# Low one-hot rows on ScalarE, earlier loads and a new order of the work in a graph layer with a gated feed-forward layer

**Profile.** One profiled execution on the slowest core, in us unless ns is written; L12 is line 12 of the kernel. 1 busy time (PEld: TensorE's weight loads), 2 busy tenths in 40 slices (PEclk: granted clock), 3 DMA queues, 4 the chain that ended last, 5 costly groups with the idle time before them and its releaser, 6 DMA issues.

```text
span 428.7 us, 7573 instructions
## 1 busy us (share of the span) xinstructions
PE 374.7 (87%) x2385; PEld 292.6 (68%) x2385; DVE 251.7 (59%) x998; ACT 153.6 (36%) x326; POOL 304.5 (71%) x312
## 2 busy tenths in 40 slices
PE   5998669399999999999999999998979869678885
PEld 3887437278877989677778877776857555455663
DVE  6689989689426999744158946324344352432542
ACT  3575326122312644132126443321343423234531
POOL 7777877777777787777777877777777777777000
PEclk9999888779999999999999999999998988969968
DMA  6986577444445434343433243434334343433100
GB/s 203 356 248 210 140 198 220 105 89 108 106 112 127 100 90 113 98 124 112 124 105 104 86 126 112 124 107 130 105 99 127 107 128 105 128 107 107 40 2 24
DMA packets 51203, 53.12 MB, mean 124 GB/s; under 512 B 29518, under 2 KB 41306, under 8 KB 51162
## 3 DMA queue, kind: packets, MB, share of 16 engines
q0 software_dynamic: 14400, 39.34, 31.6%
q1 hardware_dynamic: 32794, 9.73, 9.7%
q10 hardware_dynamic: 3968, 3.54, 2.5%
HBM read 46.10 MB, written 6.48 MB: 123 GB/s over the span
## 4 chain that ended last, share of the span: by engine, by line
POOL 53%; PE 18%; issue 17%; DVE 6%; ACT 3%; DMA 2%; SPq 0%; POOLq 0%; DVEq 0%; ACTq 0%
POOL rows L804 51%; PE hid_ps L1181 4%; POOL rows L788 2%; PE window_ps L1081 2%; PE tok_ps L1230 2%; PE agg_ps L1117 2%; PE build_ps L1026 1%; DMA x_sb<-in_x 1%; PE tok_ps L1228 1%; PE mid_ps L1167 1%; DVE stats L1319 1%; DVE row_stats L1455 1%; PE agg_ps L1026 1%; PE hid_ps L1190 1%; PE hid_ps L1194 1%
## 5 line engine op out<-in xcount | busy, mean ns | idle before, releaser
L804 POOL DMA_INDIRECT rows<-normalised_rows,src_all x264 | 264.8, 1003 | 80.4 <-issue 80.4
L1145 PE MATMUL agg_ps<-xn_all,dense 128*128 128x256 f32 (+1 forms) x300 | 70.5, 381 | 0.0
L1145 PEld LDWEIGHTS agg_ps<-xn_all,dense 128*128 128x128 f32 (+1 forms) x300 | 55.0, 188 | 9.5 <-issue 2.1
L1181 PE MATMUL hid_ps<-xt,ew_sb 128*128 128x256 f32 (+3 forms) x224 | 48.3, 362 | 1.1 <-ACT h L943 1.1
L943 ACT ACTIVATE h<-hid_ps,b_sb 128x256 f32<-128x256 f32 (+3 forms) x84 | 32.7, 442 | 45.5 <-PE hid_ps L1181 45.4
L1081 PE MATMUL window_ps<-rows,select 128*32 128x256 f32 x600 | 41.8, 404 | 6.2 <-DMA rows<-normalised_rows,src_all 3.9
L788 POOL DMA_INDIRECT rows<-in_x,src_first x36 | 37.2, 1034 | 11.0 <-issue 10.4
L1181 PEld LDWEIGHTS hid_ps<-xt,ew_sb 128*128 128x128 f32 x224 | 38.9, 194 | 7.4 <-issue 2.3
L1081 PEld LDWEIGHTS window_ps<-rows,select 128*32 128x32 f32 x600 | 18.9, 115 | 23.6 <-issue 12.4
L889 ACT ACTIVATE windows<-window_ps 128x256 f32<-128x256 f32 (+1 forms) x26 | 9.9, 382 | 63.7 <-PE window_ps L1081 63.7
L1513 DVE TENSOR_TENSOR select<-slots,rel 128x384 f32<-128x384 f32 (+1 forms) x26 | 14.0, 540 | 29.5 <-PE window_ps L1081 29.2
(11 more groups left out here) (171 smaller groups left out, 585.7 us busy)
## 6 DMA issues: line engine op xcount, KB each, us to landing
rows<-normalised_rows,src_all POOLq DMA_INDIRECT x264, 2.8
x_sb<-in_x SPq DMA_DIRECT2D x6, 512.0 KB, 9.4
normalised_rows<-xn_all ACTq DMA_DIRECT2D x6, 512.0 KB
out<-y SPq DMA_DIRECT2D x10, 256.0 KB
records<-in_rec SPq DMA_DIRECT2D x156, 1.5 KB
rows<-in_x,src_first POOLq DMA_INDIRECT x36, 3.0
ew_sb<-in_ew SPq DMA_DIRECT2D x1, 512.0 KB
x_sb<-in_x SPq DMA_DIRECT2D x2, 256.0 KB
```

The source lines that it names most:

```text
L804: pool.indirect_dma_start(rows[:, b % RING * BATCH + pos, :], None, table[:, :], bass.IndirectOffsetOnAxis(ap=src_all[:, c:c + 1], axis=0) ...
L1145: last = pe.matmul(dense_ps[0:r, t * D:(t + 1) * D], dense[:, h, t * P:t * P + r], xn_all[:, h, :], start=(h == 0 and t == 0), stop=(h == ...
L1181: last = pe.matmul(by_half(u.hid_ps[b % 2])[:, m % 2, 0:tok], w, u.xt[:, k, 0:tok], start=(k == 0), stop=(k == KD - 1))
```

**Old kernel.**

| | us |
|---|---|
| median of 3 executions | 434.5 |
| lowest and highest | 431.06 and 434.59 |
| the profiled execution | 430.46 |
| its span in the profile | 428.7 |

**Reference program.**

```python
x = x + gnn(layernorm(x), src, dst, edge_weight, W, b)      # x: (3125, 256) f32, 50000 edges
x = x + ffn(layernorm(x)[None], ...)[0]

def gnn(features, edge_src, edge_dst, edge_weight, W, b):    # edge_dst is sorted
    msgs = features[edge_src] * edge_weight[:, None]
    agg = segment_sum(msgs, edge_dst, num_segments=3125)
    return einsum('ni,oi->no', agg, W) + b

def ffn(x, ...):
    # shared: 256 -> 256 -> 128 -> 256, relu between
    # 4 experts: 256 -> 128 -> 64 -> 256, relu between
    gates = softmax(x @ gW + gb); topv, topi = top_k(gates, 2); topw = softmax(topv)
    return shared(x) + sum(topw * experts(x)[topi])
```

**Modification.** The low one-hot rows leave DVE's `onehots` and are made by ScalarE in a new function `low_halves`: for each of the four windows of a group one activation gives |lo - iota|, and one more over all four gives relu(1 - that). TensorE's `build_group` waits for both engines. SyncE issues the second block of edge records together with the first, ahead of its wait for the table, and the weights of the feed-forward part straight after the graph layer's bias. `schedule()` no longer decides when a unit opens: the units come in a given list (the same order as before), up to five are open where there were three, the ranks of all steps are new, some durations too, and its model of the time knows ScalarE's table loads and a slower TensorE after idle time. Two groups of low rows are made ahead of the scheduled list. The semaphores of the general path are shared with others.

```diff
-OPEN, BANKS = 3, 2
-NEAR, BEHIND, HURRY, FIRST = .05, .5, 4.0, 1
-BUILD, MULT, LATE = .4, 7, 25
-EARLY = 2
-STATS_BEHIND = 1
+BANKS = 2
+EARLY, FORE = 2, 2
+STATS_BEHIND = 3
+UNIT_ORDER = "G0 G1 G2 D0 G3 G4 D1 G5 G6 D2 G7 G8 G9 G10"
+RANKS = {"open": 5, "near": 0.05, "behind": 0.43, "dve_behind": 0.54, "act_behind": 0.06,
+         "hurry": 4.0, "batch": 0.2, "rawturn": 1.47, "rawlin": -4.37, "merge": -0.19,
+         "windows": 2.71, "built": 1.1, "rowstd": 2.13, "rawxt": 3.77, "rawout": 0.0, "low": 5.73,
+         "select": 5.01, "select_late": 7.38, "place": 3.85, "records": 5.05, "onehot": 2.5,
+         "rowstats": 1.63, "rowshifts": 1.29}
+BUILD_RANKS = (2.36, 3.49, -1.36)
+MULT_RANKS = (5.22, 1.41, 8.05)
+GATHER_US = 1.285
+COLD_AFTER, COLD = 1.9, 3.5
+TABLE_OF = {"std": "std", "rowstd": "std", "ex": "ex", "gex": "ex"}
+TABLE_LOAD = 1.35
...
-    free = {"pe": 36.5, "act": 38.5, "dve": 40.0, "sp": 39.0}
+    free = {"pe": 38.5, "act": 40.6, "dve": 42.0, "sp": 53.0}
...
-            ("act", "std", 1.6, lambda: needs(of("residual"))),
+            ("act", "std", 0.3, lambda: needs(of("residual"))),
...
+            i = nxt["low"]
+            if i < len(GROUPS):
+                offer(needs(at("build", i - RING) if i >= RING else 0.0, at("records", block_of(*GROUPS[i]))),
+                      RANKS["low"], ("low", i), 1.75)
...
-                      5, ("onehot", i), 1.55)
+                      RANKS["onehot"], ("onehot", i), 1.0)
...
-    while any(waiting.values()) or open_units or nxt["store"] < len(units):
-        if len(open_units) < OPEN:
-            ready = [(can_open(waiting[kind][0]), kind) for kind in "DG" if waiting[kind]]
-            ready = [(t + (LATE if kind == "D" else 0.0), kind) for t, kind in ready
-                     if t is not None and t <= min(free[e] for e in ("pe", "act", "dve")) + 1.0]
-            if ready:
-                u = waiting[min(ready)[1]].pop(0)
-                units.append(u)
-                open_units.append(u)
-                left[u] = unit_steps(u)
+    while waiting or open_units or nxt["store"] < len(units):
+        while waiting and len(open_units) < RANKS["open"]:
+            u = waiting.pop(0)
+            units.append(u)
+            open_units.append(u)
+            left[u] = unit_steps(u)
...
-            load_records(0)
+            for i in range(FORE):
+                load_records(i)
             sp.wait_ge(s_table, 16 * len(groups))
             load_linear()
+            load_weights()
+            load_shifted()
             for name, what in ORDER["sp"]:
                 if name == "load":
                     load_records(what)
-                    if what == 1:
-                        load_weights()
-                        load_shifted()
...
+            def low_halves(k):
+
+                v, g = GROUPS[k]
+                n = min(GROUP, WINDOWS[v] - g * GROUP)
+                at = REC0[v] + g * GROUP
+                if k >= RING:
+                    act.wait_ge(s_built, k - RING + 1)
+                act.wait_ge(s_parts, block_of(v, g) + 1)
+                for j in range(n):
+                    last = act.activation(low_1h[:, k % RING, j, :], iota[:, 0:P], ACT.Abs, scale=-1.0,
+                                          bias=lo_f[:, at + j:at + j + 1])
+                last.then_inc(s_away, 1)
+                act.wait_ge(s_away, k + 1)
+                act.activation(low_1h[:, k % RING, 0:n, :], low_1h[:, k % RING, 0:n, :], ACT.Relu,
+                               scale=-1.0, bias=1.0).then_inc(s_low, 1)
...
+            for k in range(EARLY):
+                low_halves(k)
...
                 pe.wait_ge(s_onehot, k + 1)
+                pe.wait_ge(s_low, k + 1)
...
-                node, high, low = node_1h[:, r, 0:n, :], high_1h[:, r, 0:n, :], low_1h[:, r, 0:n, :]
+                node, high = node_1h[:, r, 0:n, :], high_1h[:, r, 0:n, :]
...
-                dve.tensor_tensor(low, iota[:, 0:P].unsqueeze(1).to_broadcast([P, n, P]),
-                                  lo_f[:, c].unsqueeze(2).to_broadcast([P, n, P]), ALU.is_equal)
```

More of the change, by code:

```diff
@@ L140, in block_of @@
     return [(w, t0 // BLOCK) for w, t0, _ in BLOCKS].index((v, g * GROUP // BLOCK))
-OPEN, BANKS = 3, 2
-NEAR, BEHIND, HURRY, FIRST = .05, .5, 4.0, 1
-BUILD, MULT, LATE = .4, 7, 25
-EARLY = 2
-STATS_BEHIND = 1
+BANKS = 2
[13 more added lines that the diff above has]
+TABLE_LOAD = 1.35
 def schedule():
     lag = {"pe": 0.35, "act": 0.12, "dve": 0.12, "sp": 2.2}
-    free = {"pe": 36.5, "act": 38.5, "dve": 40.0, "sp": 39.0}
+    free = {"pe": 38.5, "act": 40.6, "dve": 42.0, "sp": 53.0}
     order = {e: [] for e in free}
-    done, units, left = {("load", 0): 26.0, ("records", 0): 33.5, ("select", 0): 38.0, ("place", 0): 38.5}, [], {}
+    held, cold = "std", 0.0
+    done, units, left = {("load", 0): 26.0, ("load", 1): 40.0, ("records", 0): 33.5, ("select", 0): 38.0, ("place", 0): 38.5}, [], {}
     done.update({("begin", v): 28.5 for v in range(1, len(DENSE))})
     done.update({("onehot", k): 35.0 + 1.5 * k for k in range(EARLY)})
+    done.update({("low", k): 36.0 + 2.5 * k for k in range(EARLY)})
     open_units = []
-    waiting = {"G": list(GATHERED), "D": list(DENSE)}
-    nxt = {"batch": 0, "windows": 0, "select": 1, "place": 1, "build": 0, "built": 0, "onehot": EARLY,
-           "records": 1, "mult": 0, "load": 1, "store": 0, "rowstats": 1, "rowstd": 1, "rowshifts": 1,
+    named = {f"{u.kind}{u.i}": u for u in GATHERED + DENSE}
+    waiting = [named[name] for name in UNIT_ORDER.split()]
+    nxt = {"batch": 0, "windows": 0, "select": 1, "place": 1, "build": 0, "built": 0, "onehot": EARLY, "low": EARLY,
+           "records": 1, "mult": 0, "load": FORE, "store": 0, "rowstats": 1, "rowstd": 1, "rowshifts": 1,
            "rawturn": 0, "rawxt": 0, "rawlin": 0, "rawout": 0}
@@ L181, in land @@
                     return None
-                gathered[b] = max(before, freed) + 1.305 * batch_size(b)
+                gathered[b] = max(before, freed) + GATHER_US * batch_size(b)
         return gathered[b]
@@ L225, in unit_steps @@
             ("dve", "route", 0.6, lambda: None if of("l1a") is None else of("l1a") - 1.85 * half),
-            ("act", "ex", 1.5, lambda: needs(of("route"))),
+            ("act", "ex", 0.25, lambda: needs(of("route"))),
             ("dve", "rank", 1.75, lambda: needs(of("ex"))),
@@ L258, in fixed @@
                 row = land(b) and land(b) + 2.8
-                offer(needs(at("select", b), row, at("windows", b - 1) if b else 0.0), FIRST, ("batch", b), 1.6)
+                offer(needs(at("select", b), row, at("windows", b - 1) if b else 0.0), RANKS["batch"], ("batch", b), 1.6)
             if k < len(GROUPS):
                 v, _ = GROUPS[k]
-                offer(needs(at("onehot", k), at("built", k - BANKS) if k >= BANKS else 0.0,
-                            at("residual", DENSE[v - 1]) if v and k % BANKS else 0.0), BUILD, ("build", k), 1.1)
+                offer(needs(at("onehot", k), at("low", k), at("built", k - BANKS) if k >= BANKS else 0.0,
+                            at("residual", DENSE[v - 1]) if v and k % BANKS else 0.0), BUILD_RANKS[v], ("build", k), .27 * min(GROUP, WINDOWS[v] - GROUPS[k][1] * GROUP))
             if nxt["mult"] < len(mults):
@@ L266, in fixed @@
                 offer(needs(at("built", last_build[v]), at("residual", DENSE[v - 1]) if v else 0.0),
-                      MULT, ("mult", v, h), 0.865 * DENSE[v].tok / PAIR)
+                      MULT_RANKS[v], ("mult", v, h), 0.433 * DENSE[v].T)
             r = nxt["rawturn"]
             if r < RAW_BATCHES:
-                offer(needs(at("windows", r), at("rawout", r - 1) if r else 0.0), -2, ("rawturn", r), 0.3)
+                offer(needs(at("windows", r), at("rawout", r - 1) if r else 0.0), RANKS["rawturn"], ("rawturn", r), 0.3)
             r = nxt["rawlin"]
             if r < RAW_BATCHES:
-                offer(at("rawxt", r), -2, ("rawlin", r), 0.85)
+                offer(at("rawxt", r), RANKS["rawlin"], ("rawlin", r), 0.85)
         if engine == "act":
@@ L277, in fixed @@
                 late = [at("merge", u) for u in users_of(i - KEEP)] if i >= KEEP else []
-                offer(needs(at("batch", i), *late), 2, ("windows", i), 0.4)
+                offer(needs(at("batch", i), *late), RANKS["windows"], ("windows", i), 0.4)
             i = nxt["built"]
@@ L282, in fixed @@
                 offer(needs(at("build", i), at("mult", v - 1, HI - 1) if v and g == 0 else 0.0),
-                      1, ("built", i), 0.62)
+                      RANKS["built"], ("built", i), 0.62)
+            i = nxt["low"]
+            if i < len(GROUPS):
+                offer(needs(at("build", i - RING) if i >= RING else 0.0, at("records", block_of(*GROUPS[i]))),
+                      RANKS["low"], ("low", i), 1.75)
             r = nxt["rowstd"]
             if r < RAW_BATCHES:
-                offer(at("rowstats", r), 0, ("rowstd", r), 0.3)
```

(53 more changed lines are left out.)

**Predicted.** The prediction took GpSimd's back-to-back gathers to bound the kernel. From 434.5 us it took 4 us for faster gathers and 2 us in the tail, giving 428.5 us, between 423.0 and 435.0.

**Outcome.** Change in run time: -3.5%.

The changed kernel takes 417.21 us, the kernel before 432.15 us, medians of ten executions each; the ratio is 0.965, with a 95% interval from 0.962 to 0.968. The kernel is faster by 3.5%. (The 434.5 us shown above is the median of the first three of the ten.) The profiled execution took 417.24 us, with a span of 415.5 us.

The account below looks back on a forecast made before the run.

Parts of the forecast that it names:

- ScalarE's share: On ScalarE, the low rows add 1.8 us a group, 70 us over 39 groups; it has room and GpSimd does not wait.
- I give it a quarter to a third: about 4 us off GpSimd's chain: In GpSimd's gathers, the low one-hot causes a quarter to a third of 13 us lost; moving it saves about 4 us.
- the gathers' excess of 13 us: From 50 to 250 us, some 150 gathers each lose about 0.09 us while DVE builds one-hots, 13 us in all.
- The tail: After the last gather, the last unit's rows are turned 3.7 us late; other ranks give back about half, 2 us.
- The loads: At the start, earlier records and weights and two low rows may delay 2 us, hidden behind the 36 raw gathers.
- The base: The time of the kernel before, 434.5 us, from which the forecast subtracted its gains.
- The slow side: Low rows delay ScalarE's copies; the three-deep ring stops GpSimd 0.3 us in each of 25 batches: near 440 us, chance 0.12.

**Why the prediction was wrong.**

The direction and the mechanism's place were right: GpSimd's gathers set the end, taking the low comparison from DVE made them faster, and ScalarE's share was well counted, 70 us (72.8 us measured, in 192 activations; TensorE waited for them once, 1.9 us). What this added work costs by itself no run tested. The size was wrong. Forecast were 428.5 us and at best 423.0 us; measured 417.2 us.

**The main cause.** The gain comes above all from gathers that are no longer held by DVE's comparison and the product directly behind it. Without any other part of the change, making the low rows on ScalarE took the kernel from 434.1 to 422.2 us in one comparison and from 434.5 to 420.0 us in another, and the mean of a table gather from 1003 to 978 and 984 ns. With only this part undone, the changed kernel took 427.1 us and a gather 1020 ns. (The changed kernel's own gathers took 972 and 984 ns in two profiles, so that a difference of some 12 ns means nothing; the kernel before was profiled once.)

**The step that failed: "I give it a quarter to a third: about 4 us off GpSimd's chain".** It shared out the gathers' excess of 13 us by DVE's busy time. That excess was well read: it was 15.1 us over all table gathers. But 8.6 us of it ended with the product of high and node rows and only 2.8 us with the low comparison. The product stays in the changed kernel, 39 times and as long as before. It had been costly since the low comparison stood right before it: six table gathers that began before the product were held until it ended, up to 1.87 us instead of 0.946 us, and made 5.0 of its 8.6 us. So 7.8 us (2.8 + 5.0), about half of the excess, hung on the low comparison, and not a quarter to a third. With the low rows moved and nothing else changed, no gather is held from before the product, which ends the wait of 14 and 12 gathers with 3.4 and 3.3 us in two profiles, close to the 3.6 us of the 12 that had begun in it before; with the new lists it is 5 and 9 gathers with 1.1 and 2.7 us.

A wait behind one closed stretch grows faster than its length. By arithmetic for arrivals at random, not by a measurement: the mean wait is half the stretch, and the chance to arrive in it grows too, so that two joined stretches cost four times one alone, not twice. The traces come near this: 11.4 us behind the pair, 3.3 to 3.4 us behind the product alone, and 3.8 us in the changed kernel with a reduction of the same length in the comparison's place. That last figure also speaks against the length of a group on DVE, which the reduction restores, as the main cause of the long waits. Some of the gain is lost again, since the other DVE steps end 5.2 and 6.6 us of waits where they ended 3.7 us. The first 36 gathers, straight from x, give 2.1 and 2.5 us more. In all, the move alone brought the last gather 8.7 and 7.5 us forward, and the whole change 9.6 us (7.1 us in its second profile), where 4 were forecast.

The changed kernel with an added reduction of the same length (667 ns) in the low comparison's place shows that DVE's busy time was the wrong measure: DVE was busy for 251.4 us, as before the change, yet the kernel took 420.8 us with gathers of 985 ns. Of 11 gathers that began in such a reduction with over 0.2 us left none was held; of 17 that began so in the low comparison all were. The Trainium skill, page "SBUF — State Buffer", section "Who interferes with whom", has the rule: an instruction of VectorE (DVE) with two inputs from SBUF, the on-chip memory, contends with GpSimd's reads through a shared port, and a `tensor_reduce` never does on trn2. The traces here agree: every long gather in the run with the reductions ended 0.82 us (within 0.06) after another operation, and the comparison with two operands held each of the 17.

**The tail: "can give back about half of it, 2 us".** Right in kind, small in size: the tail from the last gather's issue is 29.3 us in the changed kernel and 33.0 us before, 3.6 us less. The wait of 3.7 us before the last unit's turn vanished; since its normalised rows came later, net 1.8 us stayed, close to the forecast. Another 1.8 us fell after the turn, where the granted clock was 0.92 instead of 0.62; the sum has no such term, and what raised the clock was not tested. The new lists show tails of 27.1 to 29.3 us in five traces, the old ones 31.1 to 33.0 us in three, and with the low rows on ScalarE in both, the new lists and loads were worth 3.6 us by the medians.

**The loads: "the first table gather is held by the 36 raw ones before it, so this hides".** The start was not delayed: the first table gather began at 50.4 and 49.5 us in two profiles of the changed kernel, against 51.7 us before. But the step counted only a cost of the earlier loads and no gain. With the second block of records loaded late under the new lists, DVE waited 20.5 us for records instead of 9.0 us, and GpSimd stood for 6.0 us until 70 us because the ring of gathered rows was full. That kernel took 420.8 us, not clearly apart from the whole change, so what the earlier load is worth stays open. The step looked only at when the first table gather can start, not at the steps that feed the batches after it.

**The base.** 434.5 us was the median of three executions; ten gave 432.15 us. That put the forecast 2.3 us too high before any step of the sum. As a difference, 6 us were forecast and 14.9 us measured: the profiles place 9.6 us in the gathers and 3.6 us in the tail, and leave 1.7 us open.

**The slow side: ring waits of 0.3 us in each of 25 batches.** They did not come: in the changed kernel GpSimd never waits for a buffer; its only idle time before table gathers is the 0.30 us of issue, 80.4 us in all.

**What to carry to other kernels.**

When GpSimd's issue of gathers bounds a kernel, list the long gathers and look at which DVE operation ended just before each; price a DVE operation by what stands directly beside it, not by its share of busy time. Long operations with two on-chip operands, back to back, cost the gathers more than their sum: moving one of a pair away, or putting an operation with one input there, frees most of that time. When the bounding engine becomes faster, look at the lists that the other engines follow once more: with the last gather issued at the same time, new lists and loads gave 3.6 us of 15.5, of which the profiles show 2.1 us as a shorter tail.

**What the runs showed of the hardware.**

- A GpSimd gather of 0.946 us that meets a DVE operation with two long on-chip operands ends 0.81 to 0.87 us after that operation, up to 2.36 us long in the run with the low rows back on DVE (short operations on the one-hots, the low comparison and the product in a row). An addition with one of its two long operands in the matmul accumulators held nothing: 36 gathers in the eight traces began in the one that makes a unit's output (0.63 us on average) with over 0.2 us left, and the longest took 0.96 us. The DVE operation itself isn't longer: in the kernel before the product over 500 elements took 668 ns on average where a gather was held and 670 ns where none was.
- A DVE reduction over 512 elements of 667 ns, 39 times, didn't end a single long gather; the 11 gathers that began in one with over 0.2 us left took 0.94 to 0.96 us.
- The placement step (256 elements with scalars, one long input) ended 3 to 6 long gathers in seven of the eight traces, with 0.1 us each or less on average; some of its executions took 0.55 instead of 0.35 us.
- ScalarE's activation over 128 elements with a scale and a bias took 394 ns on average, in fours in a row that overlap (153 of them were busy for 48.5 us, 0.32 us each); over 512 elements 622 ns.
